# Attention loop: scores ahead of the output projection, and a batch's keys split in two pairs of heads

## What was changed

On TensorE the scores of step t go ahead of `add_y` of step t-3; the order becomes query projection, scores, output projection, mix. The split of the keys (`k_high` on ScalarE, `k_low` on GpSimd) is made in two instructions per batch, one for each pair of key heads: the first pair in the last step of the batch before, the second in step 0 of its own. The load of the next batch's raw keys is issued in step 1 instead of step 0. ScalarE makes the high part of the queries of step t+1 at the end of step t instead of at the start of step t+1. On VectorE `row_scores` and `add_residual` go behind `s_max`, and the bias of the queries goes behind `p_invert`, `out_norm` and the statistics.

```diff
             def score_quad(t, b, quad):
                 pe.wait_ge(qT_lo_done, t + 1)
                 if quad == 0:
-                    pe.wait_ge(kT_lo_done, b + 1)
+                    pe.wait_ge(kT_lo_done, 2 * b + 1)
+                elif quad == 2:
+                    pe.wait_ge(kT_lo_done, 2 * b + 2)
...
         @block.tensor, attend
+                    score_quad(t, b, i)
                     if not (first and i < NQUAD - 1):
                         add_y(t - 3, b if i == NQUAD - 1 else b - 1, (i + 1) % NQUAD)
-                    score_quad(t, b, i)
                     if not (first and i < 2):
                         mix(t - 2, b if i >= 2 else b - 1, (i + 2) % NQUAD)
...
+        def keys_of(part, pair):
+            return keys_by_part(part)[:, :, 2 * pair:2 * pair + 2, :]
...
-            def k_high(b, src=k_raw[:]):
+            def k_high(b, pair, src=k_raw[:]):
                 act.wait_ge(k_loaded, 16 * (b + 1))
-                wait(act, scored, NQUAD * b)
-                copy(keys_by_part(0), stored_keys(src)).then_inc(kT_hi_done, 1)
+                wait(act, scored, NQUAD * b - 2 + 2 * pair)
+                copy(keys_of(0, pair), stored_keys(src)[:, :, 2 * pair:2 * pair + 2, :]).then_inc(kT_hi_done, 1)
...
-            def k_low(b, src=k_raw[:]):
-                pool.wait_ge(kT_hi_done, b + 1)
-                pool.tensor_tensor(keys_by_part(1), stored_keys(src), keys_by_part(0).bitcast(fp32),
-                                   ALU.subtract).then_inc(kT_lo_done, 1)
+            def k_low(b, pair, src=k_raw[:]):
+                gs = slice(2 * pair, 2 * pair + 2)
+                pool.wait_ge(kT_hi_done, 2 * b + pair + 1)
+                pool.tensor_tensor(keys_of(1, pair), stored_keys(src)[:, :, gs, :],
+                                   keys_of(0, pair).bitcast(fp32), ALU.subtract).then_inc(kT_lo_done, 1)
...
         @block.sync, attend
-                    if i == 0 and not last:
-                        sp.wait_ge(kT_hi_done, b + 1)
-                        sp.wait_ge(kT_lo_done, b + 1)
+                    if i == 1 and not last:
+                        sp.wait_ge(kT_hi_done, 2 * b + 2)
+                        sp.wait_ge(kT_lo_done, 2 * b + 2)
                         load_k(b + 1)
...
         @block.gpsimd, attend
                     if i == 0 and not first:
-                        k_low(b)
+                        k_low(b, 1)
...
                         p_low(t - 2, i % 2)
+                    if i == NQUAD - 1 and not last:
+                        k_low(b + 1, 0)
...
         @block.scalar, attend
                     if first:
                         q_high(t)
-                    else:
-                        loaded_q_high(t, i % 2)
...
                         squares(t + 2)
+                    if i == 0 and not first:
+                        k_high(b, 1)
                     if i == NQUAD - 1 and not last:
-                        k_high(b + 1)
+                        k_high(b + 1, 0)
+                    if (i == NQUAD - 1 or not first) and not (last and i == NQUAD - 1):
+                        loaded_q_high(t + 1, (i + 1) % 2)
...
         @block.vector, attend
-                    if not (first and i < 2) and not (last and i >= 2):
-                        q_bias(t + 2, (i + 2) % NQUAD, b_y if first and i == 2 else b_q)
                     if not (first and i == 0):
                         p_invert(t - 1)
                     if i == 0 and has_old:
                         out_norm(b - 2)
-                        row_scores(b - 2)
+                    if i == 2 and has_far:
+                        x_statistics(b + 2)
+                    if i == NQUAD - 1 and not first:
+                        x1_statistics(b - 1)
+                    if not (first and i < 2) and not (last and i >= 2):
+                        q_bias(t + 2, (i + 2) % NQUAD, b_y if first and i == 2 else b_q)
...
-                    if i == 2 and has_far:
-                        x_statistics(b + 2)
-                        dve.wait_ge(x_stats, b + 3)
-                    if i == NQUAD - 1 and not first:
-                        x1_statistics(b - 1)
...
-                    if i == 2 and not first:
-                        add_residual(b - 1)
...
                     s_max(t)
+                    if i == 0 and has_old:
+                        row_scores(b - 2)
+                    if i == 2 and not first:
+                        add_residual(b - 1)
```

More of the change, by code:

```diff
@@ L893, in _ @@
             q_norm(0)
-            k_low(0, v_lo[:].bitcast(fp32))
+            for pair in range(2):
+                k_low(0, pair, v_lo[:].bitcast(fp32))
             weights_over(pool)
@@ L942, in attend @@
                         pool.wait_ge(x_turned, NB)
-                        pool.wait_ge(kT_hi_done, NB)
-                        pool.wait_ge(kT_lo_done, NB)
+                        pool.wait_ge(kT_hi_done, 2 * NB)
+                        pool.wait_ge(kT_lo_done, 2 * NB)
                         gather_rows(0)
@@ L1072, in kv_batch @@
                     act.wait_ge(k_projected, NB)
-                    k_high(0, v_lo[:].bitcast(fp32))
+                    for pair in range(2):
+                        k_high(0, pair, v_lo[:].bitcast(fp32))
                 act.wait_ge(head_loaded[par], 32 * nth)
@@ L1587, in attend @@
                         out_norm(b - 2)
-                        row_scores(b - 2)
+                    if i == 2 and has_far:
[4 more added lines that the diff above has]
+                        q_bias(t + 2, (i + 2) % NQUAD, b_y if first and i == 2 else b_q)
                     if i == 0 and last:
-                        dve.wait_ge(kT_hi_done, NB)
-                        dve.wait_ge(kT_lo_done, NB)
+                        dve.wait_ge(kT_hi_done, 2 * NB)
+                        dve.wait_ge(kT_lo_done, 2 * NB)
                         select_rows(0)
@@ L1598, in attend @@
                         x_low(b + 1)
-                    if i == 2 and has_far:
-                        x_statistics(b + 2)
-                        dve.wait_ge(x_stats, b + 3)
-                    if i == NQUAD - 1 and not first:
-                        x1_statistics(b - 1)
                     if i == NQUAD - 1 and has_far:
                         x_norm(b + 2)
+                    if i == 2 and has_far:
+                        dve.wait_ge(x_stats, b + 3)
                     if i == NQUAD - 1 and not first:
```

## The computation

```python
# layer 1: hidden = layernorm(x[b]) (128 x 512), encoder = ctx[b] (128 x 512), for each of 16 batches
q = (hidden_states @ Wq + bq).reshape(b, s, NH, HD).transpose(0, 2, 1, 3)          # NH 16, HD 128
k = (encoder_hidden_states @ Wk + bk).reshape(b, se, NKV, HD).transpose(0, 2, 1, 3)  # NKV 4
v = (encoder_hidden_states @ Wv + bv).reshape(b, se, NKV, HD).transpose(0, 2, 1, 3)
k = jnp.repeat(k, GROUPS, axis=1); v = jnp.repeat(v, GROUPS, axis=1)               # GROUPS 4
q = _rmsnorm(q, qn_w); k = _rmsnorm(k, kn_w)
scores = jnp.einsum('bhsd,bhed->bhse', q, k) * scale + attention_mask
probs = jax.nn.softmax(scores, axis=-1)
out = jnp.einsum('bhse,bhed->bhsd', probs, v)
x1 = x + out.transpose(0, 2, 1, 3).reshape(b, s, NH * HD) @ Wo
# layer 2: scores of the rows of layernorm(x1), the 16 largest of each batch picked, FFN block on them
```

## Where the time went without the edit

| | before |
|---|---|
| median of 3 runs | 824.5 us (824.41 to 825.52) |
| span of the profiled execution (its own device time isn't given beside it) | 821.1 us |
| TensorE matmul busy | 768.3 us (94%) |
| VectorE, GpSimd, ScalarE busy | 605.1, 596.0, 534.2 us |
| TensorE busy and granted clock, 200 to 300 us | 98.75 us, 1.00 |
| TensorE busy and granted clock, 560 to 600 us | 35.62 us, 0.96 |
| TensorE weight loads busy, 300 to 400 us | 80.98 us |

### Profiler output for the unedited kernel

How to read it: one execution, slowest core, us unless ns; L and a number is a source line. 1 busy time by engine, 2 the same in 40 slices (tenths; PEclk the granted TensorE clock), 3 DMA queues, 4 the chain that set the end, 5 groups by cost and what they waited for, 6 DMA issues and landing times. The chain is left out here.

```text
span 821.1 us, 14101 instructions
## 1 busy us (share of the span) xinstructions
PE 768.3 (94%) x3664; PEld 628.2 (77%) x3664; DVE 605.1 (74%) x1065; ACT 534.2 (65%) x1850; POOL 596.0 (73%) x625
## 2 busy tenths in 40 slices
PE   7999986999999999999999999999867799989997
PEld 5888865887878878888878878888755577877886
DVE  4787855788888888898898898897757597754122
ACT  4545445887878778778878878878643266555440
POOL 2776763787787887887887887887847297756980
PEclk9999998999999999999999999999998899999999
DMA  8777654445445445445545545544445664323620
GB/s 249 226 220 224 201 169 106 100 105 134 121 103 137 122 101 138 126 98 134 132 94 135 133 96 132 133 104 116 113 151 171 219 204 169 102 65 118 210 95 27
DMA packets 126480, 113.61 MB, mean 138 GB/s; under 512 B 12464, under 2 KB 91696, under 8 KB 126448
## 3 DMA queue, kind: packets, MB, share of 16 engines
q1 hardware_dynamic: 125872, 111.40, 48.7%
q0 software_dynamic: 576, 1.84, 0.7%
HBM read 63.90 MB, written 17.30 MB: 99 GB/s over the span
## 5 line engine op out<-in xcount | busy, mean ns | idle before, releaser
L962 POOL TENSOR_TENSOR wp_lo<-raw,wp_hi 128x512 fp32r<-128x512 f32 x88 | 114.0, 1337 | 38.5 <-ACT wp_hi L1032 38.5
L1137 ACT ACTIVATE p_row<-s_row,neg_max 128x128 f32<-128x128 f32 x256 | 100.1, 396 | 46.6 <-DVE neg_max L1462 46.5
L1908 PE MATMUL b_y<-wo_hi,oT_hi 128*128 128x512 f32 x256 | 106.7, 417 | 10.8 <-DVE oT_lo L1347 10.6
L1909 PE MATMUL b_y<-wo_lo,oT_hi 128*128 128x512 f32 x256 | 102.5, 400 | 0.0
L1910 PE MATMUL b_y<-wo_hi,oT_lo 128*128 128x512 f32 x256 | 102.5, 400 | 0.0
L910 POOL TENSOR_TENSOR pT_lo<-raw,pT_hi 128x512 fp32r<-128x512 f32 x62 | 83.8, 1352 | 25.5 <-ACT pT_hi L1032 25.5
L1908 PE MATMUL b_q<-wq_hi,xT_hi 128*128 128x512 f32 x244 | 96.2, 394 | 0.0
L1909 PE MATMUL b_q<-wq_lo,xT_hi 128*128 128x512 f32 x244 | 95.6, 392 | 0.0
L1910 PE MATMUL b_q<-wq_hi,xT_lo 128*128 128x512 f32 x244 | 95.4, 391 | 0.0
L1144 ACT ACTIVATE p_row<-p_row,p_inv 128x128 f32<-128x128 f32 x248 | 79.1, 391 | 8.8 <-DVE p_inv L1477 8.7
L1052 ACT ACTIVATE sq_junk<-q_row 128x128 bf16<-128x128 f32 x256 | 75.3, 297 | 4.1 <-DVE q_row L1433 4.1
(11 more groups left out here) (378 smaller groups left out, 2284.6 us busy)
## 6 DMA issues: line engine op xcount, KB each, us to landing
raw<-raw SPq DMA_DIRECT2D x248, 64.0 KB, 2.1
raw<-q_nrm SPq DMA_DIRECT2D x120, 64.0 KB, 2.2
q_in<-q_nrm SPq DMA_DIRECT2D x120, 64.0 KB, 2.2
cx<-in_ctx_dram SPq DMA_DIRECT2D x16, 256.0 KB, 3.3
raw<-in_L_xattn_Wq_dram SPq DMA_DIRECT2D x16, 256.0 KB, 3.3
raw<-in_L_xattn_Wo_dram SPq DMA_DIRECT2D x16, 256.0 KB, 4.1
v_store<-v_out SPq DMA_DIRECT2D x16, 256.0 KB, 3.3
k_store<-k_tr SPq DMA_DIRECT2D x64, 64.0 KB, 2.1
```

The source lines that it names most:

```text
L962: last = pool.tensor_tensor(wp_lo[n % NSLOT][:, c, :], raw[RAW_OF[n]][:, c, :], wp_hi[n % NSLOT][:, c, :].bitcast(fp32), ALU.subtract)
L1137: e = act.activation(place, row, ACT.Exp, bias=neg_max[:, h:h + 1], accum_out=p_sum[:, h:h + 1])
L1908: pe.matmul(dst, left[0], right[0], start=start, stop=False)
L1909: pe.matmul(dst, left[0], right[1], start=False, stop=False)
```

## Timing with the edit

Slower: a run takes 6.7% more time than it did.

The changed kernel takes 879.8 us (median of 4 runs, 874.6 to 881.7) against 824.5 us: ratio 1.067, 95% interval 1.064 to 1.069. It is 55 us slower, where 12 us faster was forecast.

What follows compares the result with a forecast made beforehand. The prediction took TensorE to set the attention's pace, busy 99.24 of 100 us at full clock but with hidden waits. Its terms, 14 + 4.5 + 1 - 7, saved about 12 us, giving 812 us, range 803 to 824 us.

Steps and rivals of the forecast that it cites:

- The waits for the mixed values' low part shrink: TensorE's output projection, started later behind the scores: some 14 of 20.4 us of weight-load waits were expected to go.
- 4 to 5 of the 9.0 us of waits for the probabilities' low part go too: TensorE's mix: with scores earlier in their step, 4 to 5 of 9.0 us of waits were expected to go.
- the softmax gets 2.9 us more: Attention step: scores start 311.84 - 308.93 = 2.9 us earlier, giving the softmax that much more time until its mix.
- About 1 us at the end of the attention: Last scores come 2.9 us earlier, ahead of a stretch with TensorE busy 29.74 of 40 us; perhaps 1 us shows.
- New waits for the queries' low part, VectorE's side work and the keys cost 7 us: Price term: queries lose slack ahead of the scores; with VectorE's side work and added key instructions, 7 us of new waits.
- the slack in a step 1: Queries' low part ends at 308.88 us, 3 us ahead of the scores; the new order would need it at 308.93.
- The way to the slower side that was named: Queries' low part 0.5 us late in some 60 steps: 30 us waits against 20 won, 834 us; slower outcome chance 0.16.

## Afterwards

### Why the prediction was wrong

The forecast was 12 us faster (812 us); the kernel became 55 us slower (879.8 us). The main cause is that work which arrives late was put ahead of work which TensorE needs next, in queues that are kept in order. With the bias of the queries ahead of the statistics again, the kernel took 858.6 us, 21 us less. With the low part of the second pair of keys behind that of the probabilities on GpSimd, it took 857.7 us, 22 us less. With both it took 845.3 us, and with the first pair of keys made later as well 837.9 us: these three places account for 42 of the 55 us. In that last kernel TensorE's weight loads still wait 26 us ahead of the scores between 200 and 560 us, where the kernel before has 14.6 us of waits in all; these 12 us more are about the 13 us left. What they hang on wasn't isolated. Parts of the change that were never put back by themselves are ScalarE's copy of the queries at the end of its step, the residual behind the scores' maximum on VectorE, and the load of the keys ahead of that of x.

- The waits for the mixed values' low part shrink, some 14 of 20.4 us: right. They fell to 2.4 us, 18 us won; with TensorE's order put back and all else as changed there were 19.1 us of them.
- 4 to 5 of the 9.0 us of waits for the probabilities' low part go too: wrong in sign. They rose to 24.3 us. The step reasoned that the softmax gets 2.9 us more, and didn't read GpSimd's new queue, where the second pair of keys stands ahead of the probabilities and waits for a copy that ScalarE makes late in its step, behind the squares. In the trace GpSimd idled 4.42 us there with the probabilities' high part ready. That was visible in the diff. Also, 4.3 of the 9.0 us were a single wait that the kernel after has too; between 200 and 560 us the kernel before has only 3.9 us of them.
- About 1 us at the end of the attention: not isolated by any run.
- New waits for the queries' low part, VectorE's side work and the keys cost 7 us: this is the term that failed most. Ahead of the scores TensorE waited 42 us (35.5 + 4.0 + 2.5) in the attention. The forecast read the slack in a step 1, the only one of a batch that had enough (by 0.05 us), and spread a small price over all. These rows of the kernel before show the others: in steps 0, 2 and 3, the low part on GpSimd that the scores need (in step 0 that of the keys), and below it the start of the output projection, whose place the scores take.

```profile
302.07 1.31 POOL L852 TENSOR_TENSOR kT<-k_raw,kT 128x512 fp32r<-128x512 f32 x1
300.98 0.39 PE L1908 MATMUL b_y<-wo_hi,oT_hi 128*128 128x512 f32 x1
316.30 1.29 POOL L873 TENSOR_TENSOR qT_lo<-raw,qT_hi 128x512 fp32r<-128x512 f32 x1
316.22 0.48 PE L1908 MATMUL b_y<-wo_hi,oT_hi 128*128 128x512 f32 x1
323.98 1.29 POOL L873 TENSOR_TENSOR qT_lo<-q_in,qT_hi 128x512 fp32r<-128x512 f32 x1
324.13 0.50 PE L1908 MATMUL b_y<-wo_hi,oT_hi 128*128 128x512 f32 x1 [0.29 <-DVE oT_lo L1347]
```

With the scores there, the low parts come 2.4, 1.4 and 1.1 us late; with the keys split, step 0 hangs on the queries' part instead, which ends at 300.82 + 1.30 = 302.12 us, also 1.1 us late. The scores' new place alone, tried on the kernel before, gave waits of 2.72 us in step 0, 0.78 in step 2 and 0.51 in step 3. In the kernel with the whole change the scores waited in step 3, 2.3 us, behind the statistics of x. The queries' chain crosses four engines (bias, squares, norm, transpose by DMA, high part, low part), and the longest step of a batch decides. In step 3 it held a wait of 1.71 us for the load of x, which the kernel before also had (1.3 us in one batch), but behind the bias, where it cost TensorE nothing.
- The clock wasn't in the sum at all. After 1.86 us of standing, TensorE went on at half its clock for about 3.5 us and lost another 1.6 us in that batch. The waits on the three low parts rose from 29.4 us to 68.7 us, 39.3 us; the other 16 us of the 55 are about what the clock would make: the granted clock was 0.95 to 0.97 between 200 and 560 us where the kernel before had 1.00, some 1.2 us of each batch of 34.2 us. This share is an estimate, not measured on its own.
- The way to the slower side that was named, the queries' low part late by 0.5 us in each of 60 steps, for 834 us, named the right tile. It was 2.3 us late in one step of each batch instead.

One reading of the result would also be wrong: that the scores' new place on TensorE is to blame. With TensorE's order put back and all else as changed, the kernel took 883.9 us, no less. But the new place alone, on the kernel before, took 882.7 us, since GpSimd makes the low parts of the queries and of all keys one after the other ahead of it, and TensorE waited 2.72 us in step 0. So each of the two, TensorE's order and those of the other engines, costs 59 us without the other. With the bias and the second pair of keys moved as above, TensorE's order mattered little: 839.9 us with the old one, 845.3 with the new.

### What to carry to other kernels

In a pipeline with a fixed order on each engine, read for each moved instruction what it waits for, and which ready work now stands behind it. A wait that costs nothing at the end of an engine's step can delay TensorE, and lower its clock as well, once a critical chain is queued behind it. Slack has to be read in every step of a period, and the worst one decides; a mean busy share (87% on VectorE and 82% on GpSimd in the attention of the kernel before) says nothing of it.

### What the runs showed of the hardware

A wait of about 2 us was followed by half clock on TensorE, though not each time. In the kernel after, 1.86 us without a matmul (2.29 us without a weight load) were followed by a granted clock of 0.54 and then 0.71. With the bias of the queries ahead of the statistics and the second pair of keys behind the probabilities, weight loads waited up to 2.3 us once a batch, and this stretch stayed at full clock, as did the rest from 200 to 560 us:

```profile
300.00:400.00 100.00, 94.34 (x459) 77.21 (x458) 79.61 (x154) 77.65 (x301) 77.89 (x90) 1.00 0.46 114
```

With the queries' low part made first in GpSimd's step 0 besides, and a longest wait of 2.2 us, it didn't:

```profile
300.00:400.00 100.00, 94.49 (x444) 77.48 (x443) 76.13 (x150) 74.57 (x293) 74.76 (x86) 0.97 0.44 111
```

So the length of the longest wait alone doesn't decide it; what does is left open here. TensorE's busy share is 94% in both stretches: it doesn't show that the clock differs.
